# Sorting edge numbers into slots on the PE, with the counts beside the scatter

### Which function is being tuned?

```python
h = relu(layernorm(x))
adj = zeros((n, n)); adj[src, dst] = 1; adj[dst, src] = 1     # stage 0
adj = adj + eye(n); dinv = 1 / sqrt(adj.sum(1))
x = x + (adj * dinv[:, None] * dinv[None, :]) @ (h @ weight) + bias

h = edge_attr_8                                               # stage 1
for W in (W_mlp1, W_mlp2, W_mlp3):                            # 8->64, 64->64, 64->64
    h = 1.679 * silu(h @ W / sqrt(W.shape[0]))
w1, w2, w3, w4 = split(h @ W_mlp4 / 8, 4)                     # 64 -> 512
p1 = w1 * s0 * y0          # s0, s1: projected node rows of the sender; y: edge_attr_4
p2 = (w2 * s0)[:, :, None] * y1[:, None, :]
p3 = w3[:, :, None] * s1 * y0[:, None, :]
p4 = w4 * einsum('eum,em->eu', s1, y1) / sqrt(3)
msg = segment_sum(p1..p4, receiver)                           # then mixed, added to x
# stage 2: two Chebyshev convolutions; stage 3: two relational layers, 8 types of edges
```

### What does the change do?

One block, `front_block`, takes the place of `edges_block` and `counts_block`. The payload keeps the hidden values once, not in two parts, so a row is 72 numbers and not 136; all payloads stay on chip in rows of their own, and ScalarE instead of VectorE writes them. Source and receiver number of an edge are packed into one code; for each of the 136 edge columns VectorE writes two one-hot matrices (the lane times the code, and the tile), and their product on PE, summed over all columns in one bank, puts the codes into slot order. The counts read them there. Layer norm and its transposes go between the last MLP iterations. The tensor product loads hidden values and numbers by two DMAs, turns both halves of a pair in one transpose, and multiplies 64-row halves in plain f32. Part of the pair order is worked out in the Chebyshev block.

```diff
-        self.ROW = 8 + 2 * self.HID
+        self.ROW = 8 + self.HID
-            edges_block(nc, a, v)
-            counts_block(nc, a, v)
+            front_block(nc, a, v)
...
 # front_block, GpSimd
+            pool.wait_ge(pos_ready, 1)
+            pool.wait_ge(meta_packed, 10)
             pool.wait_ge(slots_zeroed, 2 * 16 * zero_dmas)
-            with pool.Fori(0, ITERS) as i:
-                for b in range(2):
-                    pool.sem_clear(rows_set)
-                    pool.wait_ge(packed, 4 * i + 2 * b + 6)
-                    pool.tensor_tensor(row_i[b][:], row_f[b][:], zero_g[:], ALU.add).then_inc(rows_set, 1)
-                    pool.wait_ge(rows_set, 1)
-                    for k in range(G):
-                        pool.indirect_dma_start(out=v.slots, ...row_i[b][:, k:k + 1]..., in_=payload[b][:, k, :])
+            for g in range(2 * ITERS):
+                pool.wait_ge(packed, g + 1)
+                for k in range(G):
+                    j = g * G + k
+                    pool.indirect_dma_start(out=v.slots, ...pos_i[:, j:j + 1]..., in_=payload_of((j, 1))...)
+                if g == ROOT_AT:
+                    pool.wait_ge(norm_step, 2 * BINS + 1)
+                    pool.tensor_tensor(v.rstd[:], v.rstd[:], v.minus_half[:], ALU.pow).then_inc(rooted, 1)
...
 # VectorE
+            def codes(j):
+                if j >= CODES:
+                    dve.wait_ge(routed, j - CODES + 1)
+                dve.tensor_scalar(lane_hot[j % CODES][:], v.iota1[:], lane_f[:, j:j + 1], code[:, j:j + 1], ALU.is_equal, ALU.mult).then_inc(codes_set, 1)
+                dve.tensor_scalar(tile_hot[j % CODES][:], tile_no[:], tile_f[:, j:j + 1], None, ALU.is_equal).then_inc(codes_set, 1)
+            FIRST = 16
+            for j in range(FIRST):
+                codes(j)
             dve.wait_ge(v.x_in, 16)
             row_moments_dve(dve, v, norm_step)
...
+            for j in range(2 * FIRST, COLS):
+                codes(j)
...
-            dve.wait_ge(meta_in, 16)
-            dve.tensor_copy(src_f[:], v.meta[:].bitcast(I32)[:, :, 0]).then_inc(src_ready, 1)
-            dve.tensor_copy(dst_h[:], v.meta[:, :, 1]).then_inc(src_ready, 1)
+            dve.wait_ge(routed, COLS)
+            dve.tensor_copy(code_i[:], ps[:, ROUTED, 0:TILES]).then_inc(code_step, 1)
...   # low 8 bits to dst_h, the rest to src_f; then the counts in two halves as before
+                if half == 0:
+                    dve.wait_ge(scattered[0], 16 * INNER)      # INNER = 112 columns
...
 # PE
+            def route(n):
+                for j in range(next_code[0], min(COLS, next_code[0] + n)):
+                    pe.wait_ge(codes_set, 2 * j + 2)
+                    pe.matmul(ps[:, ROUTED, 0:TILES], lane_hot[j % CODES][:], tile_hot[j % CODES][:], start=(j == 0), stop=(j == COLS - 1)).then_inc(routed, 1)
+                next_code[0] = min(COLS, next_code[0] + n)
...   # in the MLP, iteration i, at four places (after each layer and after the transposes):
+                per = 3 if i >= 4 else 0
+                route(per)
...
 # tensor product
-                sp.dma_start(slot[r][:], pair).then_inc(slot_in[r], 16)
+                sp.dma_start(hidden[r][:], pair[:, :, 8:ROW]).then_inc(slot_in[r], 16)
+                sp.dma_start(slot[r][:], pair[:, :, 0:8]).then_inc(slot_in[r], 16)
...
-                for q in range(2):
-                    last = pe.transpose(path_banks(r % 2)[:, 0, q * P:(q + 1) * P], slot[r][:, q, 8:ROW], v.ident[:])
+                pe.transpose(path_banks(r % 2)[:, 0, 0:P], hidden[r][:].rearrange("p q h -> p (q h)"), v.ident[:]).then_inc(hid_turned, 1)
...
-                    pe.matmul(path_banks(b)[:, q, :], hidT[b][:, q, :], w4_parts[:, 0, :], start=True, stop=False)
-                    last = pe.matmul(path_banks(b)[:, q, :], hidT[b][:, q, :], w4_parts[:, 1, :], start=False, stop=True)
+                    rows = slice(q * HID, (q + 1) * HID)
+                    last = pe.matmul(path_banks(b)[:, q, :], hidT[b][rows, :], w4[rows, :], start=True, stop=True)
...
 # cheb_block
-    LIST_STEPS = 11
+    LIST_STEPS = 30
```

More of the change, by code:

```diff
@@ L181, in edges_block @@
     ITERS = COLS // (2 * G)
+    GROUPS = 2 * BINS
+    INNER = 28 * G
+    HALF = N // 2
+    SET = 4
+    SETS = TILES // SET
+    STEPS = SETS // 2
+    CODES = 4
+    ROOT_AT = 4
+    NORM_AT = 9
     with nc.cleanup_on_exit(), ExitStack() as c:
@@ L228, in edges_block @@
-        pre_act, acted, hidden_turned, packed, rows_set = sem("pre_act"), sem("acted"), sem("hidden_turned"), sem("packed"), sem("rows_set")
-        norm_step = sem("norm_step")
+        payload = by_dst_flat[:, 0:INNER * ROW].rearrange("p (j r) -> p j r", r=ROW)
+        payload_rest = sb("payload_rest", [P, COLS - INNER, ROW])
+        tile_no = sb("tile_no", [P, TILES])
+        lane_hot = [sb(f"lane_hot{k}", [P, P]) for k in range(CODES)]
+        tile_hot = [sb(f"tile_hot{k}", [P, TILES]) for k in range(CODES)]
@@ new lines, in front_block @@
+        code_i = sb("slot_code_i", [P, TILES], I32)
+        part_i = sb("part_i", [P, TILES], I32)
+        src_f = sb("src_f", [P, TILES])
+        dst_h = sb("dst_h", [P, TILES], F16)
+        node_no = sb("node_no", [P, N], F16)
+        place_no = sb("place_no", [P, P], F16)
+        zero_b = sb("zero_b", [P, HALF], BF16)
+        src_hot = [sb(f"src_hot{b}", [P, SET, HALF], BF16) for b in range(2)]
+        MOST = 2 * SET * (STEPS - 3)
+        dst_hot = by_src_flat.bitcast(BF16)[:, 0:MOST * P].rearrange("p (t n) -> p t n", n=P)
@@ L230, in edges_block @@
+        norm_step, rooted, norm_ready, h_ready, turned, kept = (sem(n) for n in ("norm_step", "rooted", "norm_ready", "h_ready", "turned", "kept"))
+        src_set, dst_set, hot_used, half_summed, half_kept, meta_in = (
+            sem(n) for n in ("src_set", "dst_set", "hot_used", "half_summed", "half_kept", "meta_in"))
         row_total_at = []
         zero_dmas = -(-(TILES + 2) * ROW // 2048)
+        ROUTED, TURNED = 6, 7
         blk = c.enter_context(nc.Block())
@@ L254, in _ @@
             sp.dma_start(v.b_gcn[:], broadcast_rows(a["L0_gnn_bias"], v.D)).then_inc(v.weights_in[0], 16)
-            for b in range(2):
-                sp.wait_ge(scattered[b], 16 * G * ITERS)
+            sp.wait_ge(scattered[0], 16 * INNER)
+            sp.wait_ge(scattered[1], 16 * (COLS - INNER))
+            with nc.allow_non_contiguous_dma(reason="slot meta"):
+                sp.dma_start(v.meta[:], v.slots[0:TILES * P, 0:8].rearrange("(t p) r -> p t r", p=P)).then_inc(meta_in, 16)
+            sp.wait_ge(meta_in, 16)
         @blk.gpsimd
@@ L389, in _ @@
-            dve.tensor_copy(em[:, :, 4:8], y[:]).then_inc(index_step, 1)
-            steps[0] += 5
-            dve.wait_ge(index_step, steps[0])
-            dve.tensor_scalar(em[:, :, 1], em[:, :, 1], 1.0, None, ALU.add).then_inc(index_step, 1)
-            steps[0] += 1
-            dve.wait_ge(index_step, steps[0])
-            def stage(i):
-                for b in range(2):
-                    cols = bass.ds(i * (2 * G) + b * G, G)
-                    dve.tensor_copy(a8[b][:].rearrange("p (j r) -> p j r", r=z.R8), attr[:, cols, :]).then_inc(staged, 1)
@@ L425, in _ @@
[L425 to L439 removed]
+            dve.tensor_copy(pos_i[:], pos[:]).then_inc(pos_ready, 1)
@@ new lines, in _ @@
+            dve.wait_ge(edges_in, 48)
+            for rows, cols in ((payload, slice(0, INNER)), (payload_rest[:], slice(INNER, COLS))):
+                dve.tensor_copy(rows.bitcast(I32)[:, :, 0], src_i[:, cols]).then_inc(meta_packed, 1)
+                dve.tensor_copy(rows[:, :, 1], dst_f[:, cols]).then_inc(meta_packed, 1)
+                dve.tensor_copy(rows[:, :, 2], weight[:, cols]).then_inc(meta_packed, 1)
+                dve.scalar_tensor_tensor(rows.bitcast(I32)[:, :, 3], type_i[:, cols], float(N), src_i[:, cols], ALU.mult, ALU.add).then_inc(meta_packed, 1)
+                dve.tensor_copy(rows[:, :, 4:8], y[:, cols, :]).then_inc(meta_packed, 1)
@@ new lines, in _ @@
+            for j in range(FIRST, 2 * FIRST):
+                codes(j)
+            dve.wait_ge(rooted, 1)
+            dve.scalar_tensor_tensor(v.shift[:], v.moments[:, :, 0], -1.0, v.rstd[:], ALU.mult, ALU.mult).then_inc(norm_ready, 1)
+            for j in range(2 * FIRST, COLS):
+                codes(j)
+            step(dve.tensor_tensor(passed[:], pair_no[:].unsqueeze(2).to_broadcast([P, PAIRS, BINS]),
+                                   pair_end[:].unsqueeze(1).to_broadcast([P, PAIRS, BINS]), ALU.is_ge))
@@ new lines, in _, with steps_of @@
+            dve.wait_ge(code_step, 3)
+            dve.tensor_copy(dst_h[:], part_i[:]).then_inc(code_step, 1)
+            dve.tensor_scalar(code_i[:], code_i[:], 8, None, ALU.arith_shift_right).then_inc(code_step, 1)
+            dve.wait_ge(code_step, 5)
+            dve.tensor_copy(src_f[:], code_i[:]).then_inc(code_step, 1)
+            dve.wait_ge(code_step, 6)
+            dve.wait_ge(counts_ready, 3)
```

(124 more changed lines are left out.)

318 lines of the change are left out of this document (96 added, 222 removed).

### What did one profiled run look like?

The page is one execution under the profiler, slowest core; times in us unless marked ns, Lnnn a source line. Parts: engine busy times, 40 slices in busy tenths (PEclk is TensorE's granted clock), DMA queues, the critical chain, the costliest instruction groups (busy, mean ns, idle before and its releaser), DMA issues. The chain is left out here.

```text
span 1699.8 us, 20536 instructions
## 1 busy us (share of the span) xinstructions
PE 1443.8 (85%) x5384; PEld 836.9 (49%) x5385; DVE 1001.1 (59%) x2039; ACT 539.6 (32%) x1354; POOL 837.7 (49%) x1043
## 2 busy tenths in 40 slices
PE   3666345559889999999989989989999969999995
PEld 2444222224768888888744434434444424444441
DVE  5222269655478888888773412258953427996341
ACT  2333120013367777888520010155200015420000
POOL 2777710002177777887303400034757743476774
PEclk9566579999989999999999999999999999999999
DMA  9111140000145445554454000014987752595776
GB/s 357 63 54 53 51 22 0 0 16 0 50 144 142 141 141 142 147 143 141 148 208 145 1 0 0 0 50 181 342 306 210 209 144 89 198 339 179 210 210 184
DMA packets 120045, 219.22 MB, mean 129 GB/s; under 512 B 32576, under 2 KB 53568, under 8 KB 120000
## 3 DMA queue, kind: packets, MB, share of 16 engines
q0 software_dynamic: 40832, 129.05, 25.7%
q1 hardware_dynamic: 78784, 89.54, 15.8%
q10 hardware_dynamic: 384, 0.07, 0.0%
HBM read 152.28 MB, written 66.33 MB: 129 GB/s over the span
## 5 line engine op out<-in xcount | busy, mean ns | idle before, releaser
L1448 DVE SCALAR_TENSOR_TENSOR counts_by_dst<-ps,comp,counts_by_dst 128x512 f32<-128x512 f32 x336 | 222.3, 741 | 32.4 <-ACT counts_by_src L1493 30.8
L1533 PE MATMUL ps<-basis,h_cols 128*128 128x512 f32 x512 | 223.2, 598 | 1.5 <-PEq L1154 1.5
L1049 ACT ACTIVATE hot_y<-hot,slot 128x128 f32<-128x128 f32 x608 | 184.9, 387 | 0.1
L943 POOL DMA_INDIRECT h_cols<-up_table,nodes x152 | 147.0, 967 | 44.0 <-POOL nodes L940 20.6
L1114 PEld LDWEIGHTS ps<-hot_y,msg 128*128 128x128 f32 x1216 | 155.1, 193 | 20.8 <-issue 0.6
L1114 PE MATMUL ps<-hot_y,msg 128*128 128x128 f32 x1216 | 161.6, 276 | 0.0
L1533 PEld LDWEIGHTS ps<-basis,h_cols 128*128 128x128 f32 x512 | 98.3, 193 | 124.6 <-issue 119.8
L294 POOL DMA_INDIRECT edge_slots<-payload,row_i x136 | 131.3, 966 | 42.2 <-issue 32.4
L654 POOL TENSOR_TENSOR rstd<-rstd,minus_half 128x1 f32<-128x1 f32 x32 | 17.3, 542 | 271.0 <-DVE rstd L645 271.0
L1116 PE MATMUL ps<-hot_y,msg 128*128 128x384 f32 x304 | 124.0, 489 | 0.0
L598 PE MATMUL ps<-src_hot,dst_hot 128*128 128x512 bf16 x304 | 72.9, 379 | 57.0 <-DVE src_hot L559 57.0
(11 more groups left out here) (270 smaller groups left out, 2576.9 us busy)
## 6 DMA issues: line engine op xcount, KB each, us to landing
rel_table<-counts_by_dst SPq DMA_DIRECT2D x16, 1024.0 KB, 6.0
slot<-edge_slots SPq DMA_DIRECT2D x76, 136.0 KB, 3.0
edge_slots<-zeros SPq DMA_DIRECT2D x20, 512.0 KB, 6.9
rel_table<-counts_by_dst SPq DMA_DIRECT2D x8, 1280.0 KB, 6.5
rel_table<-counts_by_src SPq DMA_DIRECT2D x4, 2048.0 KB, 14.6
basis<-in_L_gnn_basis SPq DMA_DIRECT2D x8, 1024.0 KB, 15.2
rel_table<-counts_by_dst SPq DMA_DIRECT2D x8, 768.0 KB, 3.5
weights<-in_L_gnn_W SPq DMA_DIRECT2D x4, 1024.0 KB, 14.2
```

The source lines that it names most:

```text
L943: pool.indirect_dma_start(out=G[:, r, q, :], out_offset=None, in_=v.up_table, in_offset=bass.IndirectOffsetOnAxis(ap=nodes[r][:, q:q + 1], ...
L1049: last = act.activation(hot_y[b][:, q, m, :], hot[r][:, q, :], ACT.Copy, scale=slot[r][:, q, 4 + m:5 + m])
L1448: dve.scalar_tensor_tensor(row, ps[:, 4 * (t % 2) + b, :], comp[:, layer, k:k + 1], row, ALU.mult, ALU.add).then_inc(dve_mix, 1)
L1533: last = pe.matmul(ps[:, 4 * (t % 2) + b, :], hT[:, k, t * P:(t + 1) * P], basis[:, b, k, :], start=(k == 0), stop=(k == KT - 1))
```

### How long did it take before?

| | before |
|---|---|
| time, median of 3 runs | 1698.75 us (1697.79 to 1701.07) |
| the profiled execution | 1701.75 us, span 1699.8 us |
| PE, DVE, ACT, POOL busy | 1443.8, 1001.1, 539.6, 837.7 us |

### What did the forecast say?

PE was taken to bound the front (MLP and sorting products) and the tensor product, there with VectorE close behind. Sum: 1698.75 - 48 (front) - 25 (tensor product) = about 1625 us; range 1580 to 1660 us.

### Faster or slower?

Change in run time: -4.3%.

The changed kernel takes 1626.75 us (median of 4 runs, 1621.33 to 1630.59) against 1699.13 us before, a ratio of 0.957 (95% interval 0.954 to 0.960). The forecast of 1625 us lies 2 us away; the two terms of its sum are each off by 38 us, in opposite directions.

A forecast was written before the change was run, and what follows sets the result against it.

The forecast's parts named there:

- the two terms of its sum: Front: counts freed of the scatter, 48 us less; tensor product: 0.33 us of each of 76 pairs, 25 us less.
- The counts beside the scatter: Front: counts no longer wait for the scatter, which leaves the path; PE with MLP and sorting products stands on it.
- The size of this term: Front: sorted at 185 us, first one-hot row at about 190 us instead of 238.6 us, counts keep 133 us: 48 us less.
- 160 us from about 25 us on: Front, PE: time for MLP layers, transposes and 136 sorting products (40 to 70 us), at a clock between the levels.
- The scatter's end: Front, GpSimd: scatter alone, 131.3 us busy and 32.4 us of issue gaps, runs from about 34 us to 200 us.
- The tensor product: PE-limited pairs: two full f32 products 1.84 us against four rounded 1.86 us, one transpose less; 25 us gained over 76 pairs.
- an overlap of the two: Tensor product: if the two half-height products overlap in part, more goes, until VectorE's 4.2 us a pair binds.
- The transpose that goes: Tensor product, PE: one of two transposes of a pair goes, 0.19 us.
- The longer pair list: Start of the Chebyshev block: the longer pair list hides behind PE's projections.

### Why the time was right and both terms were wrong

The kernel went from 1699.13 to 1626.75 us, and 1625 us was forecast. The main cause is that the adjacency counts no longer wait for the edge scatter: the first one-hot row moved from 238.6 to 150.1 us and the adjacency stage from 377.6 to 291.5 us, and with that wait alone put back 52.3 of these 86.1 us were gone. That the sum came out is luck, as two errors of 38 us met: a front that gained 86 us and not 48, and a tensor product that lost 13 us and did not gain 25.

**The counts beside the scatter: mechanism right, with one link missed.** It was said that the scatter leaves the path and that PE, with the sorting products, sets the start of the counts. With the counts made to wait for the scatter again and all else as changed, the kernel took 1677.3 us, 50.5 us more. PE does set the start, but not with the sorting products: the last of these started at 136.8 us, and VectorE then waited 10.1 us for PE's queue, where the last MLP layers (to 148.1 us) and a transpose of layer norm (at 149.9 us) stood ahead of the counts. With the MLP held to four groups ahead of the scatter the kernel took 1654.8 us, 28 us more; sorting ended 22.7 us later. Part of that price is the hold's own: it stops ScalarE, and PE waited 13.2 us for ScalarE's layer norm copies.

**The size of this term: wrong, as PE's path was shorter.** The step was "160 us from about 25 us on", MLP and sorting at a clock between the levels, and the first one-hot row at 190 us. Measured, PE was through with both at 148 us, 123 us after 25 us. The MLP layers, put at 56.4 + 33.4 us as they were before, took 39.5 + 21.4 us for the same products, 29 us less; the sorting products, put at 40 to 70 us, took 44.8 us (0.33 us each). PE was busy 37.0 of 40 us between 60 and 100 us at a granted clock of 1.00 (the upper level, 2.4 GHz), against 27.5 us at 0.52 before (nearly all at the lower, 1.2 GHz). The run with the MLP held shows the pace and the clock together: 31.2 of 40 us, and 0.87. How much of its 28 us is the clock and how much the wait is not separated.

Not all of the 86.1 us is overlap: with the counts waiting for the scatter, 33.8 us remain. Before, between the last scatter and the first one-hot row lay 23.2 us, 12.9 us of them the read-back of the slot numbers; in that run the gap was 3.9 us, the last scatter started at 205.4 us instead of 215.4 us, and the rows took 3.8 us less. The forecast went straight to the first row by PE's path, so this part is no error of its sum.

**The scatter's end: wrong, and without effect on the start of the counts.** From about 34 us to 200 us was said; it ran from 29.2 to 222.6 us. Its 136 instructions were busy 149.1 us and not 131.3, with 41.6 us of issue gaps and not 32.4. Up to 150 us they took 0.98 us in the mean; of the 43 behind that, 15 took about 2.02 us, each beside a 1.21 us instruction with which VectorE writes receiver rows for the counts. The counts need only the first 112 scatters, ahead of the eviction of their first half (the payloads lie where it goes): the last of these was issued at 179.7 us, the first half was summed at 220.5 us. The overlap has a small price: the counts took 136.1 us beside the scatter, and 129.3 us after it.

**The tensor product: wrong in sign.** The step was that four rounded products cost 1.86 us a pair, 76.7 + 55.7 us over 71 pairs, so that two f32 products of the same width cost no more; about 0.12 us was left for an overlap of the two. Two lines' busy times were added there whose records overlap: behind the first, a rounded product's record is 0.40 us long, but the next one starts 0.23 us after it. From the first to the transpose the four took 1.22 us, and the first started under the last 384-column product. Taken apart on the chip, by the step from a pair's 384-column products to the next pair's first message product (one step; the medians over 73 steps lie within 0.01 us):

| the path-weight products | step, us |
|---|---|
| rounded, full height, two transposes (before) | 1.79 |
| rounded, full height, one transpose | 1.69 |
| f32, full height, one transpose | 2.47 |
| f32, half height, both on the same rows | 2.81 |
| f32, half height, on different rows (the change) | 1.97 |

The transpose that goes is worth 0.10 us, not 0.19. The two plain f32 products cost 0.78 us more than the four rounded ones. The change of height between full and half costs 0.34 us, and the overlap of the two halves gives 0.84 us back. The sum is +0.18 us, over 75 steps 13 us. The new tensor product alone in the old kernel cost 12.1 us (1710.06 us against 1697.93 us), and rounded full-height products in the new kernel gave 1609.8 us, 17 us less; there the hidden values are rounded once, where the kernel before kept them in two parts.

The page TensorEngine Tiling (Array Packing) of the Trainium skill says under Key Properties that a change of the tiling mode drains the engine, and that different tiles load weights and multiply in parallel. The runs agree with both, by the 0.34 us and the 0.84 us above.

**The longer pair list: nothing of it shows.** It was to hide behind the projections; from the last message product to the end the kernel takes 863.9 us, 865.2 us before.

### What carries over to other kernels?

Busy times of two lines whose instructions alternate on TensorE do not add up: read the price of a product from start to start on the timeline. Two products that share the array by rows overlapped here (0.84 us a pair), but the change between full and part height was paid for every pair (0.34 us), and the 0.50 us left did not pay for plain f32 in place of rounded products (0.78 us). Where a stage waits for data that another engine writes to memory and reads back, look for the round trip as a gain of its own (23.2 us down to 3.9 us here). When a wait is taken away, read what the engine then waits for: here it was PE's queue, whose order kept the sorted slot numbers waiting for 10.1 us; another order was not tried.

### What was not expected of the hardware?

- The two half-height products of 512 columns in f32 overlap almost fully on different halves of the rows: 1.06 us from the first to the transpose, 1.91 us on the same half.
- Between products of 128 and 64 rows the next weight load does not run under the product ahead: idle 0.55 us and 0.76 us before it, and 0.34 us a pair in the step.
- GpSimd's scatters and VectorE's 16-bit one-hot rows slow each other. With VectorE waiting, the last 24 scatters took 967 ns in the median and at most 975 ns; beside the counts their mean was 1335 ns and the longest 2023 ns. The long ones are those beside VectorE's 1.21 us comparison of two tensors (the receiver rows); beside the sender rows alone a scatter took at most 1.11 us, and one of those rows was drawn out, up to 554 ns against 355 ns alone:

```profile
164.07 0.96 POOL L325 DMA_INDIRECT edge_slots<-counts_by_dst,pos_i  x1 [0.30 <-issue]
165.31 1.21 DVE L452 TENSOR_TENSOR counts_by_src<-place_no,dst_h 128x1024 f16 x1
165.34 2.02 POOL L325 DMA_INDIRECT edge_slots<-counts_by_dst,pos_i  x1 [0.30 <-issue]
```

The page SBUF — State Buffer of the Trainium skill (SBUF: two separate sides) puts such a slowing down to a pair of ports that GpSimd holds in turn with VectorE, where VectorE runs a two-port mode or reads two inputs from this memory while GpSimd reads there too. The numbers fit; no run here tells the port from another cause.
